# A DMA transposes the quantised rows in place of TensorE, in a layernorm, fp8-matmul and nearest-vector kernel

## The chip, the cores and the metric

The kernel runs on one core of a Trainium2 chip, as one launch. The metric is device time in microseconds. A core has five engines that run at the same time, each through its own list of instructions, and meet at semaphores: TensorE (PE, matmuls and transposes into PSUM), VectorE (DVE), ScalarE (ACT), GpSimd (POOL) and SyncE (SP, which only issues DMAs here). Sixteen DMA engines move data between HBM and the on-chip memory SBUF, and inside SBUF.

## The reference

```python
def quant_dequant(a):                 # one scale for the whole tensor
    scale = 448.0 / max(max(abs(a)), 1e-12)
    return clip(a * scale, -448, 448).astype(float8_e4m3fn).astype(float32) / scale

def reference(x, ctx, mask, gate_w, gate_b, vector_pool):   # x, ctx: (4, 512, 512)
    x = x + einsum('bmk,bkn->bmn', quant_dequant(layernorm(x)), quant_dequant(ctx)) + mask
    z = layernorm(x)
    scores = einsum('bsh,vh->bsv', z, gate_w) + gate_b       # gate_w: (1251, 512)
    i = argmax(scores, -1)
    replacement = vector_pool[minimum(i, 1249), 16]          # (1250, 33, 512)
    return x + where((i == 1250)[..., None], z, replacement)
```

## The kernel before

The 4 x 512 rows of x are 16 tiles (NT) of 128 rows (P); four tiles (TB) make one batch entry b. All of x, ctx and the gate matrix is loaded at the start. A first stage of about 60 us normalises x, finds the two maxima for the fp8 scales and prepares the gate matrix as a sum of two fp16 parts, `whi` and `wlo`.

Quantising rounds a value to fp8 by adding and subtracting a power of two that fits its exponent. For a pair of tiles (a unit) ScalarE scales into `val`, VectorE makes `magic` (two passes, L562 and L570) and adds it (L577, "shift"; the second tile of a unit is shifted by GpSimd, L426), and GpSimd subtracts it again (L326), which gives `qx` (a tile of x, bf16) or `qw` (a tile of ctx). There are seven first units (FIRST_UNITS); from then on step n of the main loop quantises tile n+5 of x and tile n+8 of ctx, and steps 8 and 9 the last three tiles of x alone.

The product of a tile needs the quantised row with its 512 columns on the partitions. `transpose_qx` on TensorE makes that with four 128 x 128 transposes into the PSUM bank `trans` (as bf16, `trans_bf`), and `copy_qxT` on ScalarE copies the bank into `qxT` in SBUF, which has two slots. `product(n)` is four matmuls of `qxT` and `qw` into the PSUM bank `prod`.

The main loop has 16 steps (n), and each engine runs its own list:
- TensorE: 12 groups of three score matmuls for tile n (three column ranges of 512, 512 and 227, each over four blocks of the 512 rows, with `whi` and `wlo` and the two parts `z2hi`, `z2lo` of the row). Between the first and the second range it transposes the quantised tile n+3; between the second and the third it transposes the normalised row of tile n+1 (`transpose_z2`, into the same PSUM bank `trans`). Behind the scores comes product(n+3).
- VectorE: maximum of the scores with the bias (L792), the sum of product and x for tile n+3 (L591), index of the maximum (L798), the row number (L800), then `magic` and the shift of the step's unit, statistics of tile n+3 (L599, L602), and `z2lo` of tile n+2 (`rest`, L607).
- GpSimd: the gather of the replacement rows (L408, an indirect DMA), its half of the shift (L426), three small instructions on the statistics, the two subtractions (L326, which for x waits until the old tile in that slot of `qx` has been transposed), and the add of the gathered row of tile n-1 (L415).
- ScalarE: `val` of a unit, `copy_qxT` of tile n+4, the normalised row of tile n+2 (L467), and `z2hi` (L472).
- SyncE: a loop that waits for L415 and stores the tile.

Nothing but these lists and the waits on semaphores sets the order. Tile numbers run ahead of steps, so that a wait is normally over when its engine comes to it.

Of the kernel before, what the change touches and what calls it, by code (L numbers as in the profile page):

```python
# [25 lines left out]
P = 128  # L26
# [19 lines left out]
def build(nc, x, ctx_in, mask, gate_w, gate_b, pool_in, out):  # L46
# [21 lines left out]
    with es:  # L68
# [12 lines left out]
        ctx_sb = sb("ctx_sb", [P, NT, D], F32)  # L81
        qw = sb("qw", [P, NT, D], BF16)
        qx = sb("qx", [P, 4, D], BF16)
        qxT = sb("qxT", [P, 2, KT, P], BF16)
        val = sb("val", [P, 2, 2, D], F32)
        magic = sb("magic", [P, 2, 2, D], BF16)
        z2 = sb("z2", [P, 4, D], F32)
# [111 lines left out]
        z2_T = sem("z2_T")  # L199
        hi_done = sem("hi_done")  # L200
        lo_done = sem("lo_done")
        scores_done = sem("scores_done")
        top_done = sem("top_done")
        idx_done = sem("idx_done")
# [46 lines left out]
        def last_tile(n):  # L251
            return n == NT - 1

        def ahead(n, k):

            return n + k < NT
# [7 lines left out]
        @block.sync  # L264
        def _(sp):
            def load_ctx(c):
                sp.dma_start(ctx_sb[:, c * TC:(c + 1) * TC, :],
                             ctx_rows[:, c * TC:(c + 1) * TC, :]).then_inc(ctx_loaded[c], 16)

            def load_x(c):  # L270
                sp.dma_start(x_sb[:, c * TC:(c + 1) * TC, :], x_rows[:, c * TC:(c + 1) * TC, :]).then_inc(x_in[c], 16)

            def load_gate(i):
                lo, hi = GATE_PIECES[i]
                sp.dma_start(gate_sb[:, lo:hi, :],
                             gate_w[lo * P:hi * P, :].rearrange("(t p) d -> p t d", p=P)).then_inc(gate_loaded[i], 16)

            for t, loaded in ((0, x_in_first), (TC // 2, x_in[0])):
                sp.dma_start(x_sb[:, t:t + TC // 2, :], x_rows[:, t:t + TC // 2, :]).then_inc(loaded, 16)
            load_ctx(0)  # L280
            for c in range(1, NCH - 1):
                load_x(c)
                load_ctx(c)
            load_gate(0)
            load_ctx(NCH - 1)
            load_x(NCH - 1)
            load_gate(1)
            sp.dma_start(gate_sb[0:GR, GF, :], gate_w[GF * P:G, :]).then_inc(gate_loaded[2], 16)
            sp.dma_start(gb[:, :], gate_b.rearrange("(o g) -> o g", o=1).to_broadcast([P, G])).then_inc(gb_loaded, 16)
            with sp.Fori(0, NT - 1) as n:  # L290
                sp.wait_ge(sum_done, n + 1)
                sp.dma_start(out_rows[n], x_sb[:, n, :]).then_inc(stored, 16)
            for i, (lo, hi) in enumerate(LAST_PIECES):
                sp.wait_ge(last_sum_done, i + 1)
                sp.dma_start(out_rows[NT - 1, :, lo:hi], x_sb[:, NT - 1, lo:hi]).then_inc(stored, 16)
            sp.wait_ge(stored, 16 * (NT - 1 + len(LAST_PIECES)))
# [3 lines left out]
        def _(pool):  # L300
# [116 lines left out]
            def step(n, b, j):  # L417
# [10 lines left out]
                if ahead(n, 3):  # L428
                    coefficients2(n + 3, (j + 3) % 2)
                if unit:  # L430
                    pool.wait_ge(qx_T, n + 2 + (n >= LAST_STEP - 1))
                    quantise(unit, n + NFIRST, (j + NFIRST) % 2, (j + 5 + (n == LAST_STEP)) % 4,
                             step=n if len(unit) == 2 else None)
                if 1 <= n < NT - 1:
# [6 lines left out]
        def _(act):  # L441
# [81 lines left out]
            gate_leading(3)  # L523
            first_values(4)
            copy_qxT(1, 1)
            copy_qxT(2, 0)
            layernorm2(0, 0, 0)
            leading(0, 0)
            first_values(5)
            act.wait_ge(gb_loaded, 16)  # L530
            act.wait_ge(bias_scale_done, 1)
            act.activation(gb[:, :], gb[:, :], ACT.Copy, scale=gam[:, 4:5]).then_inc(bias_set, 1)
            copy_qxT(3, 1)
            layernorm2(1, 1, 1)
            first_values(6)
            leading(1, 1)
# [1 line left out]
            def step(n, b, j):  # L538
                unit = unit_of(n)
                if unit:  # L540
                    act.wait_ge(quant_done, tiles_through(n + NFIRST - 2))
                    values(unit, (j + NFIRST) % 2)
                if ahead(n, 4):
                    copy_qxT(n + 4, j % 2)
                if ahead(n, 2):

                    if n >= 2:
                        act.wait_ge(sum_done, n - 1)
                    layernorm2(n + 2, (j + 2) % 4, j % 2)
                if ahead(n, 2):  # L550
                    leading(n + 2, j % 2)
# [274 lines left out]
        def _(pe):  # L826
# [4 lines left out]
                last.then_inc(qx_T, 1)  # L831

            def product(n, b, slot):
                pe.wait_ge(qxT_done, n + 1)
                for k in range(KT):
                    last = pe.matmul(prod[:, :], qxT[:, slot, k, :], qw[:, KT * b + k, :], start=k == 0, stop=k == KT - 1)  # L836
                last.then_inc(prod_done, 1)
# [48 lines left out]
            pe.wait_ge(qxT_done, 3)  # L886
            transpose_z2(0, 0)
            pe.wait_ge(x2_done, 2)
            product(2, 0, 0)
            pe.wait_ge(wlo_done, KT - POOL_GATES)  # L890
            pe.wait_ge(wlo_pool_done, POOL_GATES)

            def step(n, b, j):

                pe.wait_ge(lo_done, n + 1)
                for c, (lo, hi) in enumerate(COLS):
                    if c == 1 and ahead(n, 3):
                        transpose_qx(n + 3, (j + 3) % 4, x_quantised(n + 3))
                    if c == NC - 1 and ahead(n, 1):
                        if ahead(n, 3):  # L900
                            pe.wait_ge(qxT_done, n + 4)
                        transpose_z2(n + 1, (j + 1) % TB)
                    last = score(j % 2, j % 2, lo, hi)
                    if last_tile(n) and c == NC - 2:
# [2 lines left out]
                if ahead(n, 3):  # L907
                    pe.wait_ge(x2_done, n + 3)
                    if j == 1:
                        pe.wait_ge(quant_done, w_quantised(b + 1))  # L910
                    product(n + 3, b + (j + 3) // TB, (j + 3) % 2)

            steps(step)

# [20 lines left out]
```

## Time and profile before

| | |
|---|---|
| three runs | 202.97 us median (201.92 to 203.29) |
| profiled execution | 202.13 us, span 200.3 us |
| TensorE busy | 143.9 us (72%) |
| VectorE busy | 157.8 us (79%) |
| GpSimd busy | 133.3 us (67%) |
| ScalarE busy | 69.8 us (35%) |

The profile is one execution. Its own time is 1.83 us longer than the span, which runs from the first recorded instruction to the last. Busy shares are averages over a first stage, in which VectorE and the loads are busy and TensorE hardly at all, and the main loop from about 60 us on, in which TensorE is busy nearly without a gap.

### The profile page before, as it was taken

Reading aid. Unit: us, or ns where it says so; the run is one execution under the profiler, and the core shown is the slowest. Engines: PE = TensorE matmul, PEld = TensorE weight load, DVE = VectorE, ACT = ScalarE, POOL = GpSimd, SP = SyncE. Lnnn points to the kernel's source line nnn. Section 1 sums busy time; section 2 is a strip of 40 time slices with the busy share of each in tenths; the row PEclk is TensorE's granted clock in tenths of the full one; section 3 lists DMA queues with packets and bytes.
Section 4 is the critical chain, followed back from the end, with each engine's and each line's share of the span. In section 5 each row is a group of like instructions: output and inputs, shape, how many; then the busy total and the mean of one; then the engine's idle time right before and its main releaser. Section 6 shows DMA issues by size and latency. Waiting matters only on the chain.

```text
span 200.3 us, 2418 instructions
## 1 busy us (share of the span) xinstructions
PE 143.9 (72%) x811; PEld 83.8 (42%) x811; DVE 157.8 (79%) x264; ACT 69.8 (35%) x96; POOL 133.3 (67%) x165
## 2 busy tenths in 40 slices
PE   0000005354669689999999999999999999999900
PEld 0000005243233264664665656646646556455500
DVE  1699999899958859989989898898797594673551
ACT  2113308795636162353333423623421314021000
POOL 2416694987484959989888889889888426234440
PEclk9999999958556969999999999999999999999985
DMA  6999999997007600110320311311303222133033
GB/s 217 346 398 386 386 388 289 193 207 135 0 0 109 100 3 0 52 47 10 105 82 23 108 54 52 105 51 56 105 0 110 74 83 56 52 105 105 23 134 105
DMA packets 11529, 24.31 MB, mean 121 GB/s; under 512 B 795, under 2 KB 1051, under 8 KB 11518
## 3 DMA queue, kind: packets, MB, share of 16 engines
q1 hardware_dynamic: 8126, 15.79, 21.6%
q0 software_dynamic: 3392, 8.39, 19.6%
q8 instruction: 6, 0.10, 0.2%
q14 instruction: 5, 0.04, 0.1%
HBM read 19.98 MB, written 4.19 MB: 121 GB/s over the span
## 4 chain that ended last, share of the span: by engine, by line
PE 60%; DVE 21%; DMA 5%; POOL 5%; ACT 4%; issue 2%; SPq 0%; DVEq 0%; POOLq 0%
PE scores L849 16%; PE scores L850 16%; PE scores L851 16%; PE prod L836 7%; DVE cmax L702 4%; PE trans L842 4%; DMA ctx_sb<-in_ctx 4%; DVE stats L693 3%; DVE cmax L617 3%; DVE magic L570 2%; PE trans L830 2%; DMA z<-in_L_ffn_vector_pool,pool_row 2%; DVE magic L562 2%; POOL val L332 1%; DVE val L577 1%
## 5 line engine op out<-in xcount | busy, mean ns | idle before, releaser
L849 PE MATMUL scores<-whi,z2lo 128*128 128x512 f16 (+1 forms) x192 | 66.4, 346 | 0.5 <-DVE z2lo L607 0.5
L850 PE MATMUL scores<-wlo,z2hi 128*128 128x512 f16 (+1 forms) x192 | 66.3, 345 | 0.0
L851 PE MATMUL scores<-whi,z2hi 128*128 128x512 f16 (+1 forms) x192 | 66.1, 344 | 0.0
L408 POOL DMA_INDIRECT z<-in_L_ffn_vector_pool,pool_row x16 | 18.4, 1151 | 26.0 <-DVE pool_row L800 21.4
L607 DVE SCALAR_TENSOR_TENSOR z2lo<-trans,z2hi 128x512 f16<-128x512 f32 x16 | 11.0, 689 | 22.1 <-ACT z2hi L472 22.1
L463 ACT COPY qxT<-trans 128x512 bf16<-128x512 bf16 x16 | 9.4, 586 | 49.2 <-PE trans L830 49.2
L849 PEld LDWEIGHTS scores<-whi,z2lo 128*128 128x128 f16 x192 | 19.0, 99 | 15.8 <-DVE z2lo L607 1.4
L851 PEld LDWEIGHTS scores<-whi,z2hi 128*128 128x128 f16 x192 | 19.0, 99 | 15.8 <-issue 0.6
L864 PE MATMUL prod<-ident,spread 128*128 128x128 f32 x2 | 0.9, 462 | 33.7 <-DVE spread L629 33.7
L850 PEld LDWEIGHTS scores<-wlo,z2hi 128*128 128x128 f16 x192 | 19.1, 99 | 13.8 <-issue 0.3
L798 DVE FIND_INDEX8 idx<-top,sums 128x8 uint32<-128x1251 f32 x16 | 23.3, 1454 | 0.0
L792 DVE CUSTOM_DVE_ANT_0 sums<-scores,gb 128x1251 f32<-128x1251 f32 x15 | 21.8, 1451 | 0.0
L326 POOL TENSOR_TENSOR qx<-val,magic 128x512 bf16<-128x512 f32 x15 | 17.3, 1157 | 6.7 <-DVE val L577 6.7
L472 ACT ACTIVATE z2hi<-trans 128x512 f16<-128x512 f32 x16 | 9.6, 597 | 31.9 <-PE trans L842 31.9
L836 PE MATMUL prod<-qw,qxT 128*128 128x512 bf16 x64 | 19.2, 429 | 1.4 <-ACT qxT L463 1.4
L326 POOL TENSOR_TENSOR qw<-val,magic 128x512 bf16<-128x512 f32 x16 | 19.4, 1218 | 0.8 <-DVE val L737 0.6
L415 POOL TENSOR_TENSOR x_sb<-x_sb,z 128x512 f32<-128x512 f32 x15 | 19.0, 1270 | 1.2 <-DMA z<-in_L_ffn_vector_pool,pool_row 1.2
L562 DVE TENSOR_SCALAR magic<-val 128x1024 int16<-128x1024 int16 (+1 forms) x17 | 15.2, 893 | 0.2 <-ACT val L449 0.2
L467 ACT ACTIVATE z<-x_sb,small 128x512 f32<-128x512 f32 x16 | 13.0, 815 | 5.5 <-POOL small L367 3.3
L864 PEld LDWEIGHTS prod<-ident,spread 128*128 128x128 f32 x2 | 0.4, 182 | 33.9 <-issue 28.5
L842 PE MATMUL trans<-ident,z 128*128 128x128 f32 x64 | 10.5, 291 | 3.7 <-ACT z L467 3.7
L591 DVE SCALAR_TENSOR_TENSOR x_sb<-prod,deq,x_sb 128x512 f32<-128x512 f32 x16 | 11.9, 745 | 1.5 <-PE prod L836 1.5
(80 smaller groups left out, 232.4 us busy)
## 6 DMA issues: line engine op xcount, KB each, us to landing
ctx_sb<-in_ctx SPq DMA_DIRECT2D x4, 1024.0 KB, 13.1
x_sb<-in_mask_Bx1xS_ff POOLq DMA_DIRECT2D x4, 1024.0 KB, 14.9
out<-x_sb SPq DMA_DIRECT2D x15, 256.0 KB, 2.0
x_sb<-in_x SPq DMA_DIRECT2D x3, 1024.0 KB, 13.8
gate_sb<-in_L_ffn_gate_w SPq DMA_DIRECT2D x1, 1280.0 KB, 15.1
x_sb<-in_x SPq DMA_DIRECT2D x2, 512.0 KB, 3.9
gate_sb<-in_L_ffn_gate_w SPq DMA_DIRECT2D x1, 1024.0 KB, 14.4
gb<-in_L_ffn_gate_b SPq DMA_DIRECT2D x1, 625.5 KB, 12.7
```

Of the source, the lines that this page charges most:

```text
L326: pool.tensor_tensor(dst, val[:, slot, h, :], magic[:, slot, h, :], ALU.subtract).then_inc(quant_done, 1)
L408: pool.indirect_dma_start(out=z2[:, j, :], out_offset=None, in_=pool_rows, in_offset=bass.IndirectOffsetOnAxis(ap=pool_row[:, j:j + 1], ax ...
L415: pool.tensor_tensor(x_sb[:, n, :], x_sb[:, n, :], z2[:, j, :], ALU.add).then_inc(sum_done, 1)
L467: act.activation(z2[:, slot, :], x_sb[:, n, :], ACT.Identity, bias=small2[:, par, 2:3], scale=small2[:, par, 1:2]).then_inc(z2_done, 1)
L562: dve.tensor_scalar(magic[:, slot, 0:tiles, :].rearrange("p t d -> p (t d)").bitcast(I16), upper.rearrange("p (n h) -> p n h", h=2)[:, :, ...
L792: dve.tensor_tensor_reduce(sums[:, head:], scores[par][:, head:G], gb[:, head:], 1.0, head_top[:, 0:1] if head else LEAST, ALU.add, ALU.ma ...
L798: dve.max_index(idx8[:, par, :], top8[:, par, :], sums[:, :]).then_inc(idx_done, 1)
L836: last = pe.matmul(prod[:, :], qxT[:, slot, k, :], qw[:, KT * b + k, :], start=k == 0, stop=k == KT - 1)
L842: last = pe.transpose(trans[:, k * P:(k + 1) * P], z2[:, slot, k * P:(k + 1) * P], ident[:, :])
L849: pe.matmul(dst, z2lo[:, par, k, :], whi[:, k, lo:hi], start=k == 0, stop=False)
L850: pe.matmul(dst, z2hi[:, par, k, :], wlo[:, k, lo:hi], start=False, stop=False)
L851: last = pe.matmul(dst, z2hi[:, par, k, :], whi[:, k, lo:hi], start=False, stop=k == KT - 1)
```

## The change

From tile 3 on the row is transposed by a DMA: SyncE waits until the tile is quantised and its slot of `qxT` is free, and issues `dma_start_transpose` from `qx` to `qxT`. Each of the four slots of `qxT` has a semaphore of its own, `qx_landed`, which rises by 16 per transfer. Tiles 0 to 2 are transposed as before. `product` waits on `qx_landed` from tile 3 on; so does GpSimd before it writes a slot of `qx` again. The loop of stores on SyncE is written out, so that transposes stand between the stores.

```diff
-        qxT = sb("qxT", [P, 2, KT, P], BF16)
+        qxT = sb("qxT", [P, 4, KT, P], BF16)
...
+        PE_QX = 3
+
+        def qx_landings(t):
+
+            return 16 * sum(u % TB == t % TB for u in range(PE_QX, t + 1))
...
-            with sp.Fori(0, NT - 1) as n:
+
+            def transpose_qx(t):
+                sp.wait_ge(quant_done, x_quantised(t))
+                if t >= TB:
+                    sp.wait_ge(prod_done, t - TB + 1)
+                sp.dma_start_transpose(qxT[:, t % TB, :, :], qx[:, t % TB, :]).then_inc(qx_landed[t % TB], 16)
+
+            def store(n):
                 sp.wait_ge(sum_done, n + 1)
                 sp.dma_start(out_rows[n], x_sb[:, n, :]).then_inc(stored, 16)
+
+            transpose_qx(3)
+            transpose_qx(4)
+
+            def step(n, b, j):
+                if ahead(n, 5):
+                    transpose_qx(n + 5)
+                if n:
+                    store(n - 1)
+
+            steps(step)
...
                 if unit:
-                    pool.wait_ge(qx_T, n + 2 + (n >= LAST_STEP - 1))
+                    last_x = max(t for kind, t in unit if kind == "x")
+                    if last_x - TB < PE_QX:
+                        pool.wait_ge(qx_T, last_x - TB + 1)
+                    for kind, t in unit:
+                        if kind == "x" and t - TB >= PE_QX:
+                            pool.wait_ge(qx_landed[t % TB], qx_landings(t - TB))
...
-            copy_qxT(3, 1)
...
-                if ahead(n, 4):
-                    copy_qxT(n + 4, j % 2)
...
             def product(n, b, slot):
-                pe.wait_ge(qxT_done, n + 1)
+                if n < PE_QX:
+                    pe.wait_ge(qxT_done, n + 1)
+                else:
+                    pe.wait_ge(qx_landed[slot], qx_landings(n))
...
-                    if c == 1 and ahead(n, 3):
-                        transpose_qx(n + 3, (j + 3) % 4, x_quantised(n + 3))
                     if c == NC - 1 and ahead(n, 1):
-                        if ahead(n, 3):
-                            pe.wait_ge(qxT_done, n + 4)
                         transpose_z2(n + 1, (j + 1) % TB)
...
-                    product(n + 3, b + (j + 3) // TB, (j + 3) % 2)
+                    product(n + 3, b + (j + 3) // TB, (j + 3) % TB)
```

In the rows of instructions below, a row is an instruction (or so many alike), what it writes <- what it reads, and the semaphores that it waits on. Line numbers are those of each kernel's own file. First TensorE in a step of the main loop, between the first and the second range of the scores. Before, the transposes of the quantised row `qx` stand there:

```order
L850 MATMUL scores<-wlo,z2hi 128x512
L851 MATMUL scores<-whi,z2hi 128x512
L830 MATMUL trans<-ident_bf,qx 128x128 [waits quant_done]
L830 MATMUL trans<-ident_bf,qx 128x128 x3
L849 MATMUL scores<-whi,z2lo 128x512
L850 MATMUL scores<-wlo,z2hi 128x512
```

Now the second range follows the first, and the product behind the scores waits for the landing:

```order
L879 MATMUL scores<-whi,z2lo 128x227
L880 MATMUL scores<-wlo,z2hi 128x227
L881 MATMUL scores<-whi,z2hi 128x227
L866 MATMUL prod<-qw,qxT 128x512 [waits qx_landed3,x2_done]
L866 MATMUL prod<-qw,qxT 128x512 x3
L879 MATMUL scores<-whi,z2lo 128x512 [waits lo_done]
```

The transposes and the wait for ScalarE's copy have left TensorE's list; the wait of the product has another source.

SyncE's list before, from its last load on, is a loop over the stores:

```order
L289 DMA gb<-in_L_ffn_gate_b 128x1251
L290 UNCONDITIONAL_BRANCH
L290 ISA
L292 ISA [waits sum_done]
L292 DMA out<-x_sb 128x512
L290 REGISTER_ALU
L290 COMPARE_AND_BRANCH
L295 DMA out<-x_sb 128x256 [waits last_sum_done] x2
```

Now transposes (L302) and stores (L306) take turns, with the transposes of tiles 3 to 6 in front:

```order
L296 DMA gb<-in_L_ffn_gate_b 128x1251
L302 DMA_TRANSPOSE qxT<-qx 128x4x128 [waits quant_done]
L302 DMA_TRANSPOSE qxT<-qx 128x4x128 [waits prod_done,quant_done] x3
L306 DMA out<-x_sb 128x512 [waits sum_done]
L302 DMA_TRANSPOSE qxT<-qx 128x4x128 [waits prod_done,quant_done]
L306 DMA out<-x_sb 128x512 [waits sum_done]
```

A store now stands behind the transpose of a tile that is six ahead of it.

ScalarE in one step before:

```order
L463 COPY qxT<-trans 128x512 [waits qx_T]
L467 ACTIVATE z<-x_sb,small 128x512 [waits coef2_done]
L472 ACTIVATE z2hi<-trans 128x512 [waits z2_T]
L453 ACTIVATE val<-z_sb,qscale 128x512 [waits quant_done]
L453 ACTIVATE val<-ctx_sb,qscale 128x512
```

And now, a step and the first instruction of the next:

```order
L497 ACTIVATE z<-x_sb,small 128x512 [waits coef2_done]
L502 ACTIVATE z2hi<-trans 128x512 [waits z2_T]
L483 ACTIVATE val<-z_sb,qscale 128x512 [waits quant_done]
L483 ACTIVATE val<-ctx_sb,qscale 128x512
L497 ACTIVATE z<-x_sb,small 128x512 [waits coef2_done]
```

The copy out of PSUM, which waited for TensorE ahead of the normalised row, is gone from tile 3 on.

## Rows read from the trace of the kernel before

**Rows 1.** The page, chain that ended last: shares by engine, by line.

```profile
PE 60%; DVE 21%; DMA 5%; POOL 5%; ACT 4%; issue 2%; SPq 0%; DVEq 0%; POOLq 0%
PE scores L849 16%; PE scores L850 16%; PE scores L851 16%; PE prod L836 7%; DVE cmax L702 4%; PE trans L842 4%; DMA ctx_sb<-in_ctx 4%; DVE stats L693 3%; DVE cmax L617 3%; DVE magic L570 2%; PE trans L830 2%; DMA z<-in_L_ffn_vector_pool,pool_row 2%; DVE magic L562 2%; POOL val L332 1%; DVE val L577 1%
```

**Rows 2.** Chain in order of time, one steady step: start, duration, what.

```profile
117.18 0.22 PE trans L830 x4
```

**Rows 3.** Windows, a step: us; busy PE, PEld, DVE, ACT, POOL; PEclk; DMA.

```profile
98.63:106.52 7.89, 7.89 (x49) 4.59 (x48) 7.20 (x13) 3.21 (x5) 6.92 (x10) 1.00 0.21 66
```

**Rows 4.** Timeline of TensorE: start, duration, line, form, [idle before <-releaser].

```profile
65.48 0.39 PE L830 MATMUL trans<-ident_bf,qx 128*128 128x128 bf16 x4
...
70.73 1.05 PE L842 MATMUL trans<-ident,z 128*128 128x128 f32 x4 [2.27 <-ACT z L467]
...
73.85 1.21 PE L836 MATMUL prod<-qw,qxT 128*128 128x512 bf16 x4
...
89.87 1.03 PE L836 MATMUL prod<-qw,qxT 128*128 128x512 bf16 x4
...
97.77 1.03 PE L836 MATMUL prod<-qw,qxT 128*128 128x512 bf16 x4
```

**Rows 5.** Timeline of VectorE, steps 1 to 8.

```profile
82.12 0.66 DVE L607 SCALAR_TENSOR_TENSOR z2lo<-trans,z2hi 128x512 f16<-128x512 f32 x1
...
95.51 0.69 DVE L577 TENSOR_TENSOR val<-val,magic 128x512 f32<-128x512 f32 x1
...
101.70 1.05 DVE L562 TENSOR_SCALAR magic<-val 128x1024 int16<-128x1024 int16 x1
...
103.25 0.69 DVE L577 TENSOR_TENSOR val<-val,magic 128x512 f32<-128x512 f32 x1
...
104.58 0.18 DVE L602 BATCH_NORM_AGGREGATE mv<-mv_stats 128x2 f32<-128x6 f32 x1
105.31 0.69 DVE L607 SCALAR_TENSOR_TENSOR z2lo<-trans,z2hi 128x512 f16<-128x512 f32 x1 [0.56 <-ACT z2hi L472]
...
144.78 0.69 DVE L607 SCALAR_TENSOR_TENSOR z2lo<-trans,z2hi 128x512 f16<-128x512 f32 x1 [0.88 <-ACT z2hi L472]
```

**Rows 6.** Timeline of GpSimd, first unit 4 and steps 0 to 3.

```profile
63.56 1.15 POOL L326 TENSOR_TENSOR qx<-val,magic 128x512 bf16<-128x512 f32 x1 [2.64 <-DVE val L577]
...
84.20 1.16 POOL L326 TENSOR_TENSOR qx<-val,magic 128x512 bf16<-128x512 f32 x1
...
90.96 1.16 POOL L326 TENSOR_TENSOR qx<-val,magic 128x512 bf16<-128x512 f32 x1
...
93.19 1.27 POOL L415 TENSOR_TENSOR x_sb<-x_sb,z 128x512 f32<-128x512 f32 x1
...
96.30 1.15 POOL L426 TENSOR_TENSOR val<-val,magic 128x512 f32<-128x512 f32 x1 [0.31 <-DVE val L577]
...
100.94 1.26 POOL L415 TENSOR_TENSOR x_sb<-x_sb,z 128x512 f32<-128x512 f32 x1
...
104.03 1.15 POOL L426 TENSOR_TENSOR val<-val,magic 128x512 f32<-128x512 f32 x1 [0.32 <-DVE val L577]
...
106.44 1.16 POOL L326 TENSOR_TENSOR qx<-val,magic 128x512 bf16<-128x512 f32 x1
```

**Rows 7.** The page, groups: ScalarE's copy; busy, mean ns | idle before, releaser.

```profile
L463 ACT COPY qxT<-trans 128x512 bf16<-128x512 bf16 x16 | 9.4, 586 | 49.2 <-PE trans L830 49.2
```

**Rows 8.** The line of SyncE's store: ns min/median/max, first and last start.

```profile
L292 SPq DMA_DIRECT2D out<-x_sb x15: 338/339/368, 94.7 to 192.9; - x15
```

**Rows 9.** DMA view: a queue (packets, MB, share); issues (KB each, us to landing).

```profile
q1 hardware_dynamic: 8126, 15.79, 21.6%
...
x_sb<-in_mask_Bx1xS_ff POOLq DMA_DIRECT2D x4, 1024.0 KB, 14.9
...
out<-x_sb SPq DMA_DIRECT2D x15, 256.0 KB, 2.0
...
out<-x_sb SPq DMA_DIRECT2D x2, 128.0 KB, 1.8
```

More of the change, by code:

```diff
@@ L201, in build @@
         lo_done = sem("lo_done")
+        qx_landed = [sem(f"qx_landed{i}") for i in range(TB)]
         scores_done = sem("scores_done")
@@ L525, in _ @@
             copy_qxT(1, 1)
-            copy_qxT(2, 0)
+            copy_qxT(2, 2)
             layernorm2(0, 0, 0)
@@ L888, in _ @@
             pe.wait_ge(x2_done, 2)
-            product(2, 0, 0)
+            product(2, 0, 2)
             pe.wait_ge(wlo_done, KT - POOL_GATES)
```

## The prediction, before the result was known

> **What bounds the kernel now.** I read the profile's chain of work that ended last first. TensorE carries 60% of it, VectorE 21%, and the largest lines are the three score matmuls [rows 1]. So a TensorE instruction taken out of the loop can shorten the span, provided that nothing else is nearly as late. The chain in order of time shows the four transposes of the quantised row of one steady step as 0.22 us of that path [rows 2]. The windows view gives a whole step, from the end of one product to the end of the next: 7.89 us, TensorE busy for all of it at full granted clock (1.00, its 2.4 GHz level), VectorE 7.20 us, GpSimd 6.92 us [rows 3]. That looks like 0.7 us of slack on VectorE and more on GpSimd, but an average hides chains that run from one engine to another and back, so I read the steps engine by engine in the timelines [rows 4 to 6].
>
> **What is removed.** Tiles 3 to 15 lose their four transposes each: 13 x 0.22 = 2.9 us of TensorE. Not all of it is on the path.
> - Tile 3 is transposed in step 0 at 65.48. Behind it TensorE sits idle for 2.27 us until 70.73, waiting for ScalarE's normalised row [rows 4], which itself hangs on GpSimd's statistics. Gain 0: the idle time grows.
> - Tile 4 is transposed in step 1. Step 2 needs VectorE's z2lo that began at 82.12 and took 0.66, and VectorE had no idle time before that one [rows 5]: it is VectorE that sets when step 2 starts. Gain 0.
> - Tiles 5 to 15 (steps 2 to 12) follow without a TensorE wait. VectorE waits 0.56 and later 0.88 us for ScalarE's z2hi in each step [rows 5], so TensorE leads. Bound: 11 x 0.22 = 2.4 us.
>
> ScalarE loses 13 copies of 0.59 us. It waited for the transposes far longer than it worked: 49.2 us over the 16 copies [rows 7]. Gain 0. TensorE's wait for the copy ahead of the z2 transposes goes too. No idle time stands there in the steady steps, so that is 0 as well.
>
> **What is late next.** GpSimd and VectorE form a loop. VectorE's shift (L577) ends at 95.51 + 0.69 = 96.20 and GpSimd's shift (L426), which needs it, starts at 96.30. GpSimd then works without a gap to the end of the gathered add (L415) at 100.94 + 1.26 = 102.20 [rows 6]. VectorE's exponent pass (L562), issued at 101.70, lasts 1.05 us and ends at 102.75, 0.55 behind the add; its next shift ends at 103.25 + 0.69 = 103.94, and GpSimd's next one starts at 104.03 [rows 5, 6]. From 96.30 to 104.03 is 7.73 us. Today TensorE's 7.89 covers that. Without the transposes TensorE would need 7.89 - 0.22 = 7.67 and the loop's 7.73 would decide. The earliest z2lo in this loop is at 104.58 + 0.18, with a gap of 0.04 as between other instructions 104.80, against 105.31 now [rows 5]; five loops later at 104.80 + 5 x 7.73 = 143.5 against 144.78: gain 1.3 by then. The last tiles bring less VectorE and GpSimd work (the loop's units end), TensorE leads again, and tiles 13 to 15 give 3 x 0.22 = 0.66. Sum: **1.9 us** in place of 2.4. Steps 13 to 15 and the tail have no such transposes and move as they are.
>
> **What is added.** Thirteen transfers of 128 KB on SyncE's queue. SyncE has nothing else to do there but 15 stores. In its order the transpose of tile n+5 stands ahead of the store of tile n-1. The store needs GpSimd's add of step n, which comes after the quantising of tile n+5 in the same step, so the new wait is over before the store could go; and only the kernel's end waits for stores. The issues themselves cost SyncE about 0.34 us each, as a store's does [rows 8], off the path.
>
> What counts is whether a transposed row lands before its product. Call L the time from the end of GpSimd's quantising to the moment when TensorE may start. The deadlines, with TensorE's start moved earlier by what it has gained by then:
> - tile 3: quantised at 63.56 + 1.15 = 64.71, product at 73.85: 9.1 us. Tile 4 has more.
> - tile 5: quantised at 84.20 + 1.16 = 85.36, product at 89.87 - 0.22: **4.3 us**, the tightest, since GpSimd comes late out of the first units.
> - tile 6: 90.96 + 1.16 = 92.12, product at 97.77 - 0.44: 5.2 us, and the tiles to 13 about the same [rows 4, 6]. Tiles 14 and 15 have over twice that.
>
> No row has a DMA transpose, so L is bounded by others. Below: a store of 128 KB on the same queue lands 1.8 us after its issue [rows 9], and the first store was issued at 94.7, 0.24 behind the add that released it (93.19 + 1.27 = 94.46) [rows 6, 8]: L = 2.0. Above: the destination has 128 x 4 runs of 256 bytes, 512 in all, 32 for each of 16 DMA engines. Packets of the hardware queue took 0.216 x 16 x 200.3 / 8126 = 85 ns each [rows 9], for 2 KB on average; if a short one costs as much, 32 x 85 ns = 2.7 us come on top: L = 4.7. The slowest transfer of the page, the mask's 1 MB with 14.9 us [rows 9], is the far end, but it moves eight times the bytes and accumulates. I take the middle of 2.0 and 4.7, **3.4 us**: inside every deadline, so the transfers cost nothing. At 4.7 tile 5 is 0.4 late. The last mask transfer is still moving when tile 3 goes; even twice the L would fit there.
>
> A page reads otherwise. The Trainium skill, "VectorE: DVE Perf Modes", section on the three transpose paths, puts a 128x128 bf16 transpose at 390 ns on TensorE and 1309 ns through the DMA crossbar, and sends such a transpose to TensorE where PSUM will do. No row here shows the second figure; the first is far above this trace's 0.22 us for four pipelined ones. Four blocks one after the other would be an estimated 5.2 us, which is rival 2 below, and the gain would fall from 1.9 to about 1.0.
>
> **Rivals.**
> 1. *The loop of VectorE and GpSimd gives way* (the exponent pass finds a gap on GpSimd, or takes its place ahead of the add). Then all 2.4 us come: 202.97 - 2.4 = 200.6. Against it: the pass ended 0.55 behind the add in each step that I followed, whatever its own start.
> 2. *The row lands a little late*, L between 4.3 and 5.7. Tile 5 then stalls TensorE once, by L - 4.3; the stall gives tiles 6 and 7 that much more room. In the middle, with L = 5.0, the gain is 1.9 - 0.7 = 1.2: 201.8. It needs a piece to cost little more than the 85 ns at which the upper bound was taken.
> 3. *The row lands clearly late and the kernel gets slower.* A late product delays the scores of the step behind it, so the quantising of a tile three steps on, and so that tile's product: a loop of three steps. From the start of a product to the end of that quantising is 17.5 us at the least: the product and the scores and z2 transposes behind it 7.7 (a step less the row's transposes), from the end of the scores at 97.77 through VectorE's maximum, index and row to GpSimd's shift at 104.03 another 6.26, and from there to the end of quantising at 106.44 + 1.16 another 3.6 [rows 4, 6]. Three steps of 7.67 hold 23.0, so L above 5.5 stalls tiles 8 and 11 as well, by L - 5.5 each. Break-even: (L - 4.3) + 2 (L - 5.5) = 1.9, L = 5.7. If the crossbar writes pieces of 128 bytes in place of 256, at the 85 ns of a packet, L = 2.0 + 64 x 0.085 = 7.4; stalls 3.1 + 2 x 1.9 = 6.9, less 1.9: 5.0 slower, 208.0. For it: many short pieces, and no row that shows them cheap. Against it: a store of 256 KB lands in 2.0 us, one of 128 KB only 0.2 sooner [rows 9], so most of a landing is fixed.
> 4. *The change does not do what it says*: TensorE saves the transposes but waits as long for something else, and the time stays at 203.0. The loop above would have to take 7.89 in place of 7.73. I count this with rival 2.
>
> **How the numbers follow.** The profiled execution took 202.13 us, 1.83 more than its span; less 1.9 that is 200.2. The median of the three runs is 0.84 higher, so I predict 202.97 - 1.9 = **201.1**. Chances: the forecast 0.47, rival 1 0.13, rivals 2 and 4 together 0.14, rival 3 0.26. A measurement of this kernel tells about 1% (2.0 us) from no change, and the forecast lies just inside that. Faster by over 1%: rival 1, and the forecast where scatter helps it, 0.27. Within 1%: most of the forecast, and rival 2, 0.45. Slower by over 1%: L above 6.4 in rival 3, and a little for what no row shows, 0.28. The range goes from 199.9 (rival 1 with the scatter of the runs) to 208 (L at 7.4); slower landings than that, about 0.15, stay out. The forecast's own range is 200.3 to 201.9.
>
> **What would show it.** Right: no transposes and no idle time ahead of the products from tile 5 on; steps of about 7.73 us to step 8 or so and 7.67 in steps 10 to 12; VectorE's wait ahead of z2lo shrunk to nearly nothing; 1.8 to 4.7 us from a transpose's issue to its landing. Wrong: TensorE idle ahead of a product with the DMA as releaser, at tile 5 once (rival 2) or at tiles 5, 8 and 11 (rival 3); or steps of 7.67 from step 3 on with VectorE still waiting (rival 1). A slowdown of matmuls, or of GpSimd's gathers, beside the new transfers would be something that no row here lets me price.

## The result, and the profile after

The changed kernel takes 200.57 us (199.96 to 200.74, four runs), beside 202.72 us (201.92 to 203.29, four runs) for the kernel before on the same chip: ratio 0.9891, 95% interval 0.9849 to 0.9933. That is 2.15 us between the medians, where 1.9 was forecast. As a gain the interval of the ratio runs from 1.4 to 3.1 us, so these times alone can't tell 1.9 from the bound of 2.4. The profiled execution took 200.72 us with a span of 198.9; before it was 202.13 and 200.3. One execution of a kernel below, the one that issues at the gather, took 471.72 us for no cause that the record shows, and is left out of its median.

The chain that ended last, shares by engine and by line, of the changed kernel:

```profile
PE 54%; DVE 25%; DMA 6%; POOL 5%; ACT 5%; issue 3%; SPq 0%; DVEq 0%; POOLq 0%
PE scores L879 15%; PE scores L880 14%; PE scores L881 14%; PE prod L866 6%; DMA ctx_sb<-in_ctx 4%; PE trans L872 4%; DVE cmax L729 4%; DVE stats L720 3%; DVE cmax L644 3%; DVE magic L597 3%; DVE magic L589 3%; DMA z<-in_L_ffn_vector_pool,p
```

Beside [rows 1], TensorE's share fell from 60 to 54% and VectorE's rose from 21 to 25%: in part of the loop the way back now runs through VectorE. No transfer of a quantised row is on it.

The windows view of the changed kernel, four steps, each from one product's start to the next: us; busy PE, PEld, DVE, ACT, POOL; granted clock; DMA share, GB/s.

```profile
82.53:90.60 8.07, 7.85 (x46) 4.29 (x45) 7.64 (x15) 2.63 (x5) 6.94 (x9) 1.00 0.24 57
90.60:98.27 7.67, 7.67 (x46) 4.36 (x45) 7.53 (x13) 2.63 (x5) 6.92 (x9) 1.00 0.33 96
98.27:105.94 7.67, 7.67 (x46) 4.37 (x45) 7.53 (x13) 2.63 (x5) 6.91 (x9) 1.00 0.29 82
...
136.66:144.40 7.74, 7.74 (x46) 4.28 (x45) 7.60 (x13) 2.44 (x4) 7.00 (x9) 1.00 0.29 87
```

Against 7.89 us in [rows 3] a step now takes 7.67, less by the 0.22 us of the four transposes, at the same granted clock. The first of the four has a wait of 0.22 us for z2lo, as VectorE sets its start; the last, near the end of the heavy part, is 0.07 longer. VectorE is busy for 7.53 us of the 7.67. That looks nearly full, but part of it is one instruction held up beside GpSimd's add, as the next view suggests and the late kernel below bears out.

VectorE and GpSimd in the step that answers to [rows 5, 6], changed kernel: start, duration, line, form, [idle before].

```profile
102.20 1.49 DVE L589 TENSOR_SCALAR magic<-val 128x1024 int16<-128x1024 int16 x1
...
105.61 0.67 DVE L634 SCALAR_TENSOR_TENSOR z2lo<-trans,z2hi 128x512 f16<-128x512 f32 x1
...
144.31 0.66 DVE L634 SCALAR_TENSOR_TENSOR z2lo<-trans,z2hi 128x512 f16<-128x512 f32 x1
```

```profile
97.23 1.15 POOL L451 TENSOR_TENSOR val<-val,magic 128x512 f32<-128x512 f32 x1 [0.31 <-DVE val L604]
...
99.64 1.16 POOL L351 TENSOR_TENSOR qx<-val,magic 128x512 bf16<-128x512 f32 x1
...
101.87 1.26 POOL L440 TENSOR_TENSOR x_sb<-x_sb,z 128x512 f32<-128x512 f32 x1
...
104.97 1.15 POOL L451 TENSOR_TENSOR val<-val,magic 128x512 f32<-128x512 f32 x1 [0.32 <-DVE val L604]
```

GpSimd's add (L440) ends at 101.87 + 1.26 = 103.13 and VectorE's exponent pass (L589) at 102.20 + 1.49 = 103.69, 0.56 behind it: as in the rows of before. The pass now starts 0.33 us behind the start of the add, where it was 0.76, and lasts 1.49 us in place of 1.05. GpSimd's shift (L451) starts every 7.74 us. The loop of the two engines is where the prediction put it, at the pace that it gave (7.73). VectorE no longer waits ahead of z2lo (L634), where it waited 0.56 [rows 5].

What that loop cost shows in the starts of TensorE's products, beside those of z2lo. The products of tiles 5 and 6, 10 to 12 and 15, and the z2 transposes of three steps:

```profile
90.60 1.03 PE L866 MATMUL prod<-qw,qxT 128*128 128x512 bf16 x4
98.27 1.03 PE L866 MATMUL prod<-qw,qxT 128*128 128x512 bf16 x4
...
104.33 0.60 PE L872 MATMUL trans<-ident,z 128*128 128x128 f32 x4
...
128.95 1.03 PE L866 MATMUL prod<-qw,qxT 128*128 128x512 bf16 x4
135.01 0.64 PE L872 MATMUL trans<-ident,z 128*128 128x128 f32 x4
136.66 1.03 PE L866 MATMUL prod<-qw,qxT 128*128 128x512 bf16 x4
142.73 0.66 PE L872 MATMUL trans<-ident,z 128*128 128x128 f32 x4
144.40 1.03 PE L866 MATMUL prod<-qw,qxT 128*128 128x512 bf16 x4
...
167.48 1.03 PE L866 MATMUL prod<-qw,qxT 128*128 128x512 bf16 x4
```

None of them waits for a transposed row. From tile 5 to tile 10 the products come every 7.67 us, although the loop beside them takes 7.74. z2lo starts 0.35 us ahead of the product in a step without pressure, and TensorE needs it only once the product is through. The loop takes some 0.06 us a step of this lead: 105.61 against 105.94 is 0.33, 144.31 against 144.40 is 0.09. That still leaves room, since in the first window above z2lo began 0.54 us behind the product (83.07 against 82.53) and cost 0.22. What the loop uses up is the lead of another result, ScalarE's row (L497), which waits for the same add L440 and which the z2 transposes read:

```profile
103.17 0.81 ACT L497 ACTIVATE z<-x_sb,small 128x512 f32<-128x512 f32 x1 [4.06 <-POOL x_sb L440]
...
141.87 0.81 ACT L497 ACTIVATE z<-x_sb,small 128x512 f32<-128x512 f32 x1 [4.55 <-POOL x_sb L440]
```

The first of these rows ends at 103.98, 0.35 us ahead of the transposes at 104.33; the second at 142.68, 0.05 ahead of those at 142.73. So the last three steps of the heavy part take 7.71, 7.74 and 7.73, and the four z2 transposes (L872) take 0.64 and 0.66 us in place of 0.60. All ten steps to the product of tile 15 take 76.88 us (167.48 - 90.60), 0.18 more than ten times 7.67. Of the bound, 0.18 us is all that the loop took.

The new transfers: SyncE's line (duration in ns, first and last start), its landings, one issue in the timeline, and the queue.

```profile
L302 SPq DMA_TRANSPOSE qxT<-qx x13: 1190/1196/1267, 65.7 to 156.2; - x13
...
DMA to landing us min/median/max: 2.4/2.4/5.4
```

```profile
100.83 1.20 SPq L302 DMA_TRANSPOSE qxT<-qx  x1
```

```profile
q1 hardware_dynamic: 15198, 17.49, 26.4%
```

The quantised row is ready at 99.64 + 1.16 = 100.80; SyncE issues 0.03 us later and is taken up by the issue for 1.20 us, where a store takes 0.34 [rows 8]. The data land 2.4 us after the issue's start, so L was 2.45, against the 3.4 that I took from [rows 6, 8, 9]. The first transfer, beside the mask's last accumulating load, took 5.4 and had 9.1. Against [rows 9] the queue has 7,072 packets more, 544 for each transfer, and they took (0.264 x 198.9 - 0.216 x 200.3) x 16 = 148 us of engine time: an estimated 21 ns each (19 by a second profile of the same kernel), not 85.

The spans differ by less (1.4 us) than the loop gained. From z2lo of tile 1 to that of tile 13 it was 168.46 - 72.44 = 96.02 us and is now 167.13 - 73.40 = 93.73: 2.29 less. The profiled execution of after lost 0.96 before tile 1, where its first context load landed later (8.31 us of the chain, 7.34 before). The second profile, of the run at the end of the experiments, did not show this: z2lo of tile 1 at 72.20, with 93.67 for the loop. So the loop, and not the span of one execution, is compared from here on.

### The profile page after: what moved, and what is told of

Same layout as the page of the kernel before. It is cut to its first block, busy times and chain, and to the rows that moved or that the text cites. A ratio compares the mean times of both kernels' runs of the same rounds, so it can differ in the third digit from the quotient of the medians.

```text
span 198.9 us, 2235 instructions
## 1 busy us (share of the span) xinstructions
PE 140.5 (71%) x759; PEld 80.2 (40%) x759; DVE 162.2 (82%) x264; ACT 63.2 (32%) x83; POOL 134.2 (67%) x165
## 4 chain that ended last, share of the span: by engine, by line
PE 54%; DVE 25%; DMA 6%; POOL 5%; ACT 5%; issue 3%; SPq 0%; DVEq 0%; POOLq 0%
PE scores L879 15%; PE scores L880 14%; PE scores L881 14%; PE prod L866 6%; DMA ctx_sb<-in_ctx 4%; PE trans L872 4%; DVE cmax L729 4%; DVE stats L720 3%; DVE cmax L644 3%; DVE magic L597 3%; DVE magic L589 3%; DMA z<-in_L_ffn_vector_pool,pool_row 2%; DVE z2lo L634 2%; DVE idx L825 2%; DVE val L604 1%
## 5 line engine op out<-in xcount | busy, mean ns | idle before, releaser
L433 POOL DMA_INDIRECT z<-in_L_ffn_vector_pool,pool_row x16 | 19.4, 1211 | 21.3 <-DVE pool_row L827 19.8
L497 ACT ACTIVATE z<-x_sb,small 128x512 f32<-128x512 f32 x16 | 13.0, 814 | 54.0 <-POOL x_sb L440 41.7
L634 DVE SCALAR_TENSOR_TENSOR z2lo<-trans,z2hi 128x512 f16<-128x512 f32 x16 | 10.8, 678 | 15.4 <-ACT z2hi L502 15.3
L589 DVE TENSOR_SCALAR magic<-val 128x1024 int16<-128x1024 int16 (+1 forms) x17 | 20.4, 1202 | 0.2 <-ACT val L479 0.2
L440 POOL TENSOR_TENSOR x_sb<-x_sb,z 128x512 f32<-128x512 f32 x15 | 19.0, 1269 | 1.2 <-DMA z<-in_L_ffn_vector_pool,pool_row 1.2
L872 PE MATMUL trans<-ident,z 128*128 128x128 f32 x64 | 10.7, 295 | 4.0 <-ACT z L497 4.0
L720 DVE BATCH_NORM_STATS2 stats<-x_sb 128x6 f32<-128x512 f32 x16 | 10.2, 681 | 3.3 <-DMA x_sb<-in_x 3.2
```

Source lines behind the costliest of these rows:

```text
L433: pool.indirect_dma_start(out=z2[:, j, :], out_offset=None, in_=pool_rows, in_offset=bass.IndirectOffsetOnAxis(ap=pool_row[:, j:j + 1], ax ...
L440: pool.tensor_tensor(x_sb[:, n, :], x_sb[:, n, :], z2[:, j, :], ALU.add).then_inc(sum_done, 1)
L589: dve.tensor_scalar(magic[:, slot, 0:tiles, :].rearrange("p t d -> p (t d)").bitcast(I16), upper.rearrange("p (n h) -> p n h", h=2)[:, :, ...
L720: dve.bn_stats(stats[:, t, :], x_sb[:, t, :]).then_inc(st_done, 1)
L872: last = pe.transpose(trans[:, k * P:(k + 1) * P], z2[:, slot, k * P:(k + 1) * P], ident[:, :])
```

## The experiments

All are edits of the changed kernel, except where the text says otherwise. The ratios are to the kernel before, timed on the same chip.

**Are the transfers hidden?** No row is transposed from tile 3 on and nothing waits for one; the products read the transposed rows of tiles 0 to 2 again, which leaves that part of the computation out.

```diff
-            transpose_qx(3)
-            transpose_qx(4)
...
-                if ahead(n, 5):
-                    transpose_qx(n + 5)
...
-                else:
-                    pe.wait_ge(qx_landed[slot], qx_landings(n))
...
-                    product(n + 3, b + (j + 3) // TB, (j + 3) % TB)
+                    product(n + 3, b + (j + 3) // TB, (n + 3) % PE_QX)
```

> From tile 3 on no row is transposed at all; the products read one of the three rows that were transposed before (so the sums for tiles 3 to 15 are of other rows). Theory (the transfers are hidden and cost nothing): the time of the changed kernel within noise, 200.6 us, ratio to before 0.989 +- 0.004, steps of 7.74 us in the loop as with the transfers, landings no part of it. Rival (the transfers slow something down: issues, packets beside the gathers, SBUF writes beside the engines): faster than the changed kernel by what they cost, steps under 7.74, ratio under 0.985.

Measured: 199.89 us, 0.9869 (0.9822 to 0.9916), the same as the change within the intervals. The sharper number is the loop: 93.66 us without transfers, 93.73 with. In the step that answers to the third window above every engine but the DMA works as long as before:

```profile
98.27:105.94 7.67, 7.67 (x46) 4.36 (x45) 7.53 (x13) 2.63 (x5) 6.92 (x9) 1.00 0.20 68
```

The thirteen transfers cost the loop at most 0.07 us.

**Tiles 3 and 4 back on TensorE and ScalarE.**

```diff
-        PE_QX = 3
+        PE_QX = 5
...
-            transpose_qx(3)
-            transpose_qx(4)
...
+                    if c == 1 and n + 3 < PE_QX:
+                        transpose_qx(n + 3, (j + 3) % 4, x_quantised(n + 3))
```

ScalarE's two copies and TensorE's waits for them come back with this.

> Tiles 3 and 4 are transposed by TensorE and copied by ScalarE as before the change, from tile 5 on the DMA does it. Theory (those two gained nothing: TensorE waits for the normalised row in step 0, VectorE sets the start of step 2): the time of the changed kernel, ratio 0.989 +- 0.004; the wait of 2.5 us in step 0 is 2.3 again, z2lo of tile 2 starts as long after that of tile 1 as in the changed kernel (9.67 us). Rival (each tile gains its 0.22): 0.4 us slower, z2lo of tile 2 0.2 later.

Measured: 200.25 us, 0.9888 (0.9851 to 0.9925); z2lo of tile 2 follows that of tile 1 by 9.67 us, as in the changed kernel, and the loop takes 93.66. TensorE transposes tile 3's row again and then waits:

```profile
66.44 0.39 PE L857 MATMUL trans<-ident_bf,qx 128*128 128x128 bf16 x4
71.97 1.09 PE L872 MATMUL trans<-ident,z 128*128 128x128 f32 x4 [2.55 <-ACT z L494]
```

Eleven transfers give what thirteen give. The wait of 2.55 us is as long as the changed kernel's 2.54, not the 2.27 of [rows 4] that I expected back. It says little of the change: the second profile of the changed kernel has 3.12 us there, the kernel without transfers 2.13. The last transfer, of tile 15, took 4.3 us to land here (2.4 in the changed kernel), with nothing beside it that explains this; no product waited for it.

**A later issue: the store first.** SyncE issues the store of tile n - 1 ahead of the transpose of tile n + 5, so that the transpose waits for GpSimd's add.

```diff
-                if ahead(n, 5):
-                    transpose_qx(n + 5)
                 if n:
                     store(n - 1)
+                if ahead(n, 5):
+                    transpose_qx(n + 5)
```

> SyncE's store of tile n-1 goes ahead of the transpose of tile n+5, so the transpose waits for GpSimd's gathered add as well: 2.3 us later and one store's issue of 0.36, L = 2.45 + 2.7 = 5.1 us. Theory (deadlines from tile 6 on of 98.27 + 0.17 - 93.07 = 5.4 and 106.11 - 100.80 = 5.3 us, tile 5 untouched because step 0 has no store): still just in time, ratio 0.989 as the changed kernel, TensorE idle ahead of a product by 0.1 us at the most. Rival (the row is needed earlier than I read, or has more in hand): idle time ahead of the products at tiles 6 to 13 of some tenths each and a slower kernel, ratio over 0.995.

Measured: 203.33 us, 1.0028 (0.9999 to 1.0057). The expectation missed: the whole gain is gone. TensorE stands ahead of three products with the DMA as releaser, at tile 6 for 1.11 us, at tile 9 for 0.67 and at tile 12 for 0.48. The product of tile 13 is late as well, though the view names no releaser: it starts 1.91 us after the z2 transposes (154.43 - 152.52), where the next one starts 1.61 after them. The first and the third:

```profile
98.97 1.02 PE L866 MATMUL prod<-qw,qxT 128*128 128x512 bf16 x4 [1.11 <-DMA qxT<-qx]
...
146.47 1.02 PE L866 MATMUL prod<-qw,qxT 128*128 128x512 bf16 x4 [0.48 <-DMA qxT<-qx]
```

SyncE's issues and GpSimd's at tiles 6, 7 and 13, and what the DMA view gives for the stretch round each of the three (issue to landing last):

```profile
95.32 1.23 SPq L302 DMA_TRANSPOSE qxT<-qx  x1
...
103.03 1.23 SPq L302 DMA_TRANSPOSE qxT<-qx  x1
...
150.65 1.22 SPq L302 DMA_TRANSPOSE qxT<-qx  x1
```

```profile
91.34 1.16 POOL L351 TENSOR_TENSOR qx<-val,magic 128x512 bf16<-128x512 f32 x1
...
95.00 1.36 POOL L433 DMA_INDIRECT z<-in_L_ffn_vector_pool,pool_row  x1 [0.16 <-issue]
...
103.22 1.32 POOL L433 DMA_INDIRECT z<-in_L_ffn_vector_pool,pool_row  x1 [0.66 <-issue]
...
150.79 1.09 POOL L433 DMA_INDIRECT z<-in_L_ffn_vector_pool,pool_row  x1 [0.58 <-issue]
```

```profile
qxT<-qx SPq DMA_TRANSPOSE x1, 3.5
...
qxT<-qx SPq DMA_TRANSPOSE x1, 2.4
...
qxT<-qx SPq DMA_TRANSPOSE x1, 3.6
```

Tile 6's row is quantised at 91.34 + 1.16 = 92.50. The transpose is issued 2.82 us later, which I had counted, and lands 3.5 us after that, which I had not; the product starts at 98.97, L = 6.47. Without its wait it would have started at 98.97 - 1.11 = 97.86, 5.36 us after the quantising, where the prediction gave 5.2 as the deadline. A landing is thus not 2.4 us wherever it is put. It was 3.5, 3.6, 3.4 and 3.6 for tiles 6, 9, 12 and 13, and 2.4 for tiles 7, 8, 10 and 11.

**Is it the store in front, or the gather beside it?** Two kernels part them. In the first the transpose is issued early, as in the change, but with the store of tile n - 2 right ahead of it on the queue.

```diff
             def transpose_qx(t):
                 sp.wait_ge(quant_done, x_quantised(t))
+                if t >= 7:
+                    store(t - 7)
...
-                if n:
+                if n >= NT - 5:
+                    store(n - 2)
+                if last_tile(n):
                     store(n - 1)
```

> The transpose of tile n+5 is issued as early as in the changed kernel, but the store of tile n-2 goes right ahead of it on the same queue, at a time when no gather moves. In the run with the store first, transposes landed 3.5 us after their issue at tiles 6 and 9 and 2.4 at tile 7. Theory A (the packets of the gather that ran beside them did that): landings stay at 2.4 us. Theory B (the 256 KB store ahead of them in the queue did): landings of 3.5 us from tile 7 on. Either way L stays under 4.3 us and TensorE has no stall: 200.6 us.

Measured, one run: 198.86 us, too few to compare by time; the loop takes 93.66, as in the changed kernel. The landings of the steady steps (issues at 99.48, 107.19, 114.91 and 122.64, each 0.4 us behind its store's) are 2.4 us, with the gather issued 2.1 us later. A store in front alone does nothing.

In the second, SyncE waits for the add ahead of the transpose, but issues the store behind it, so that the transpose goes out beside the gather with nothing in front.

```diff
                 if n:
+                    sp.wait_ge(sum_done, n)
+                if ahead(n, 5):
+                    transpose_qx(n + 5)
+                if n:
                     store(n - 1)
```

> SyncE waits for GpSimd's add of the step (the store's own wait) ahead of the transpose of tile n+5, and the store comes behind the transpose: the transpose is issued about 0.15 us ahead of the step's gather, with no store in front of it on the queue. With the store in front, three landings took 3.4 to 3.6 us, each where the gather was issued no more than 0.05 us after the transpose, and four took 2.4. Theory: the gather alone does it. Then tile 6 lands 3.5 us after its issue, 5.9 us after its row was quantised, against a deadline of 5.36: TensorE idles about 0.5 us ahead of that product, and again every two or three tiles; ratio to the kernel before 0.993 to 1.000. Rival: it takes the store in front as well (three transfers at once). Then every landing from tile 6 on is 2.4 us, the row is there 4.8 us after quantising, no product waits, and the ratio is that of the changed kernel, 0.989.

Measured: 201.81 us (three runs), 0.9932 (0.9907 to 0.9956). Neither theory is right as written, and the count that both start from is one short: it leaves out tile 13 of the kernel with the store first, late with a gather that started 0.14 us behind the transpose. Tiles 6 to 12 landed in 2.4 us, and tile 13 in 3.9, with one stall:

```profile
153.32 1.02 PE L868 MATMUL prod<-qw,qxT 128*128 128x512 bf16 x4 [1.31 <-DMA qxT<-qx]
```

The issues of tiles 12 and 13 on SyncE, and the gathers of these steps on GpSimd:

```profile
141.57 1.20 SPq L302 DMA_TRANSPOSE qxT<-qx  x1
...
149.30 1.26 SPq L302 DMA_TRANSPOSE qxT<-qx  x1
```

```profile
141.72 1.34 POOL L435 DMA_INDIRECT z<-in_L_ffn_vector_pool,pool_row  x1 [0.17 <-issue]
...
149.44 1.09 POOL L435 DMA_INDIRECT z<-in_L_ffn_vector_pool,pool_row  x1 [0.17 <-issue]
```

Both gathers start 0.15 us behind the transpose. But the first ends its issue at 143.06, 0.29 behind the end of the transpose's (142.77); the second ends at 150.53, 0.03 ahead of it (150.56). Read so, both kernels agree. In the five landings of 3.4 to 3.9 us the gather ended its issue first, by 0.03 to 0.19 us, or, at tile 13 with the store first, only 0.01 behind (151.88 against 151.87). In the eleven of 2.4 us (four with the store first, seven here) the transpose ended first, by 0.28 us and more. That fits a transfer which goes behind a gather's packets when these are first in line, and needs no store ahead of it. It holds only close by: in the late kernel below the gathers ended 2.46 us ahead of the transposes, and these landed in 2.4. The rule was read from these landings after the fact; no run was made to foretell one with it.

**A clearly late row.** For tiles 5 to 12 SyncE also waits until GpSimd has done its shift for tile t - 3.

```diff
             def transpose_qx(t):
                 sp.wait_ge(quant_done, x_quantised(t))
+                if 5 <= t <= 12:
+                    sp.wait_ge(shift_pool_done, t - 3)
```

> The transposes of tiles 5 to 12 wait in addition for GpSimd's shift of the next step, which ends 4.4 us (tile 5) to 5.3 us after the row is quantised: L = 6.8 to 7.8 us. Theory (the deadlines are as I worked them out, and a late product delays the scores behind it): tile 5 stalls TensorE by about 2.3 us; then product, scores, VectorE's row, GpSimd's shift and the landing close a loop of two steps, 0.86 + 6.8 + 6.3 + 1.15 + 2.45 = 17.5 us, so steps of about 8.8 us up to tile 12: 9 us slower than the changed kernel, about 209 us, ratio 1.03. Rival (there is room elsewhere that takes the delay up, and the landing is not critical at these sizes): ratio under 1.01.

Measured: 214.54 us, 1.0607 (1.0564 to 1.065): 14 us above the changed kernel, where I expected 9. The first stall is 2.50 us, near the 2.3 expected; but then every product to tile 12 stalls by 1.44 to 1.52, and a step takes about 9.3 us, not 8.8. Products and VectorE:

```profile
93.28 1.02 PE L868 MATMUL prod<-qw,qxT 128*128 128x512 bf16 x4 [2.50 <-DMA qxT<-qx]
102.56 1.02 PE L868 MATMUL prod<-qw,qxT 128*128 128x512 bf16 x4 [1.44 <-DMA qxT<-qx]
```

```profile
94.34 0.75 DVE L620 SCALAR_TENSOR_TENSOR x_sb<-prod,deq,x_sb 128x512 f32<-128x512 f32 x1 [2.00 <-PE prod L868]
...
95.08 1.46 DVE L827 FIND_INDEX8 idx<-top,sums 128x8 uint32<-128x1251 f32 x1
...
96.64 0.69 DVE L591 TENSOR_SCALAR magic<-val 128x1024 int16<-128x1024 int16 x1
```

VectorE's add of the product (L620) stands ahead of the index (L827) in its list. A product that is late by 2.50 makes VectorE wait 2.00 us there, and with it the gather, GpSimd's shift and the next transpose, in the same step. That is a loop of one step, closed by the wait that this kernel adds, where the expectation had one of two. In the changed kernel the same add stands ahead of the shift of tile t + 2, so that the way back there takes two steps, where the prediction's third rival had three; no run shows that loop by itself. The last row has a second use. Here the exponent pass runs while GpSimd waits for the index, and it takes 0.69 us, not 1.49.

**Is VectorE full?** VectorE takes its statistics ahead of the exponent pass, so that the pass begins later.

```diff
+                if ahead(n, 3):
+                    moments2(n + 3, 1 - par)
...
-                    moments2(n + 3, 1 - par)
```

> VectorE does the statistics of tile n+3 (L626) ahead of the exponents of the step's unit, so that the exponent pass starts 0.7 us later, when GpSimd's gathered add is over. Theory (the loop of VectorE and GpSimd, closed by the exponent pass that ends 0.55 us behind the add, sets the 7.74 us of steps 3 to 9): the pass takes 0.7 us in place of 1.55, VectorE waits again for z2hi ahead of z2lo, steps of 7.67 us in all of 3 to 12; 7 x 0.07 = 0.5 us less than the changed kernel, ratio to before about 0.987. Rival (VectorE is simply full, 7.53 us of work in 7.67): another of its instructions takes the stretch, steps stay at 7.74.

Measured: 199.82 us, 0.986 (0.9826 to 0.9893, six runs). VectorE, then GpSimd, in a steady step:

```profile
117.38 1.12 DVE L589 TENSOR_SCALAR magic<-val 128x1024 int16<-128x1024 int16 x1
...
120.18 0.69 DVE L634 SCALAR_TENSOR_TENSOR z2lo<-trans,z2hi 128x512 f16<-128x512 f32 x1 [0.40 <-ACT z2hi L502]
```

```profile
116.68 1.27 POOL L440 TENSOR_TENSOR x_sb<-x_sb,z 128x512 f32<-128x512 f32 x1
...
119.78 1.15 POOL L451 TENSOR_TENSOR val<-val,magic 128x512 f32<-128x512 f32 x1 [0.32 <-DVE val L604]
...
127.51 1.15 POOL L451 TENSOR_TENSOR val<-val,magic 128x512 f32<-128x512 f32 x1 [0.32 <-DVE val L604]
```

VectorE has 0.40 us to spare again, so it is not full; yet GpSimd's shift still comes every 7.73 us, and the pass, begun 0.70 us after the add, ends at 118.50, again 0.55 behind the add's end (117.95). I had expected it to last 0.7 us. The loop is GpSimd's own work plus this hand-over, whatever the order on VectorE. From tile 7 to tile 11 z2lo still comes every 7.72 or 7.73 us, each time behind a wait for ScalarE, whose row waits for GpSimd's add: the loop holds TensorE without VectorE being full. So the ratio is the expected one by luck. The gain came in an early step, from z2lo of tile 1 to that of tile 2, which took 8.93 us in place of 9.67, and part of it was lost again behind that. The Trainium skill, "SBUF — State Buffer", section "Who interferes with whom", states that VectorE's two-port forms and GpSimd hold one pair of SBUF ports in turn, each for a whole instruction, and names the tensor-scalar operation among those that can take such a form. The 0.69 us beside an idle GpSimd and the end 0.55 behind the add in the other steps agree with this.

**The changed kernel once more**, with six runs.

> The changed kernel once more, beside the run with the statistics first: 200.6 us, ratio 0.989 +- 0.003.

Measured: 200.34 us, 0.9891 (0.9862 to 0.992): the first result again. The interval of the kernel with the statistics first overlaps this one, and its loop is 0.26 us shorter (93.41). It beats the kernel before and can't be told from the changed kernel by time.

## Why the prediction was right, and where its steps were not

- **What is removed.** Tiles 3 and 4 gain nothing: right, shown by putting both back. The bound of 11 x 0.22 = 2.4 for tiles 5 to 15: right, a step fell from 7.89 to 7.67.
- **ScalarE's copies, gain 0.** Right as far as shown: no idle time of TensorE in the steady steps had hung on them, and a step became shorter by just the 0.22 us of the transposes. No run took away the transposes and left the copies.
- **The loop of VectorE and GpSimd.** Right in its place and pace (7.74 for 7.73), and in the exponent pass's end 0.55 behind the add. Its price was mis-sized. I let z2lo's start stand for TensorE's and so took 0.5 off the bound (2.4 to 1.9). The loop did delay z2lo: from tile 1 to tile 10 the gain is 72.34 - 70.91 = 1.43, where 1.3 was forecast. But 0.25 of that delay was z2lo's lead over its use, and came back in the last steps, which gave 0.86 in place of 0.66. TensorE itself lost 0.18. So the loop's gain was 2.29, and the time came out near rival 1's (200.6) without rival 1's mechanism: the loop did not give way, it had slack in front of it. The median of 200.57 lies in the forecast's own range too: the time can't tell the two apart, the traces do.
- **What the loop does to TensorE.** I had it act through z2lo alone. It reached TensorE through ScalarE's row and the z2 transposes, which wait for the same add, and only once the row's lead of 0.35 us at tile 5 was used up.
- **What is added.** L was 2.45, not 3.4: a packet of the transpose costs some 20 ns, not the 85 from which I took the upper bound, and the value lay near the store's 2.0. The middle of the two bounds was a guess that cost nothing, as any L below 4.3 gives the same time. SyncE's issue takes 1.20 us in place of the 0.34 that I took from a store; nothing waited for SyncE, so it cost nothing. The estimate of 5.2 us, worked out from the Trainium skill, "VectorE: DVE Perf Modes", section "The three transpose paths", did not come about: the whole row lands in 2.4. Another page of the Trainium skill, "Advanced Engine Details and Errata", section "X-Bar Transpose (TRN2)", says that such transfers are as fast as ordinary ones; against a store of the same 128 KB, 1.8 us [rows 9], this trace has 2.4, so it is slower by a third.
- **Deadlines.** The 5.2 us of tile 6 is near the 5.36 that the kernel with the store first showed when it broke it. Tile 5 had 1.9 us to spare, tiles 6 to 13 had 2.5 to 2.8.
- **Rivals 2 and 3** did not happen here. A late row does slow the kernel as rival 3 says, but its way back was not the shortest. In the kernel with the store first the stalls come at tiles 6, 9, 12 and 13, where the transfer meets the gather; in the late kernel they come in every step, through the wait added there. The way back through VectorE's add ahead of the index, of two steps, was in the code and I did not follow it.
- **What would have shown it.** VectorE's wait ahead of z2lo shrank to nothing from tile 4 to tile 11, save 0.25 us at tile 3, and no product waits. The 7.73 us that I looked for in TensorE's steps is there only in the last three of the heavy part, and 7.67 in those before: the reverse of the order that I gave.

## What to carry to other kernels

Work taken off the bound engine is paid out until the next loop's pace is met, but a loop that is only a little slower first uses up the lead that its results have over their use: multiply the difference by the steps and compare it with the shortest such lead before taking it off the gain. A transfer put in place of an engine's work is free as long as its whole way, from the producer's end to the consumer's start, is shorter than the time between them; find that time for the tightest tile, and issue the transfer as soon as its source is ready, since two microseconds of delay on a queue can bring it beside another transfer and cost the whole gain. For the price of being late, follow every instruction that stands behind the late one on the engine that waits, not only the data.

## What the runs showed of the hardware that was not expected

- The issue of a transpose of 128 x 512 bf16 takes SyncE 1.20 us, against 0.34 for a store (0.57 for a store issued right behind a transpose).
- It lands 2.4 us after its issue starts, in 544 packets of some 20 ns of engine time each (an estimate from the queue's share); 3.4 to 3.9 us in the five cases where a gather's issue on GpSimd ended from 0.19 us before to 0.01 after its own, 5.4 beside the mask's accumulating load, and 4.3 once with no cause found.
- VectorE's pass over 128 x 1024 int16 takes 0.69 us beside a GpSimd that waits, and up to 1.57 beside a running add of GpSimd, with its end 0.55 us behind that add's.
